# Eighteen score units of the first cross-attention batch, computed in the last iterations of self-attention

**Profiler page.** The page is one execution under the profiler, slowest core; times in us unless marked ns, Lnnn a source line. Parts: engine busy times, 40 slices in busy tenths (PEclk is TensorE's granted clock), DMA queues, the critical chain, the costliest instruction groups (busy, mean ns, idle before and its releaser), DMA issues. The chain is left out here.

```text
span 1189.8 us, 52719 instructions
## 1 busy us (share of the span) xinstructions
PE 1151.4 (97%) x23164; PEld 821.6 (69%) x23164; DVE 799.1 (67%) x2090; ACT 538.0 (45%) x764; POOL 382.9 (32%) x773
## 2 busy tenths in 40 slices
PE   6999899999999999999999999999997999999997
PEld 3566488888888888888888888888884545445443
DVE  3699578888888888888888888788852131514224
ACT  1455155555555555555555555555552231212110
POOL 2576423222322322232223223222301442434343
PEclk9999699999999999999999999999997999999999
DMA  8500045455544454455545445444300000000000
GB/s 242 141 6 2 2 124 144 130 145 171 159 134 137 138 146 138 142 144 154 140 132 147 132 132 145 134 135 132 83 4 1 1 1 1 16 1 8 8 5 28
DMA packets 90833, 112.53 MB, mean 95 GB/s; under 512 B 10429, under 2 KB 89469, under 8 KB 90621
## 3 DMA queue, kind: packets, MB, share of 16 engines
q1 hardware_dynamic: 90620, 109.30, 32.5%
HBM read 107.45 MB, written 1.84 MB: 92 GB/s over the span
## 5 line engine op out<-in xcount | busy, mean ns | idle before, releaser
L830 DVE TENSOR_REDUCE mx<-ps 112x1 f32<-112x500 f32 (+1 forms) x768 | 487.5, 655 | 125.3 <-PE ps L712 119.1
L951 ACT ACTIVATE probsT<-ps 125x1008 f32<-125x1008 f32 (+1 forms) x384 | 376.0, 979 | 322.3 <-PE ps L755 322.3
L712 PE MATMUL ps<-ctxT,qbd 32*112 32x500 f32 x1536 | 456.8, 637 | 3.3 <-POOL qbd L625 2.2
L742 PE MATMUL ps<-qbd,ctxT 32*125 32x112 f32 x6144 | 440.5, 281 | 0.0
L742 PEld LDWEIGHTS ps<-qbd,ctxT 32*125 32x125 f32 x6144 | 370.1, 184 | 1.3 <-issue 0.5
L775 PEld LDWEIGHTS ps<-probsT,ctx_ones 125*32 125x32 f32 x12288 | 174.3, 109 | 90.0 <-issue 90.0
L775 PE MATMUL ps<-probsT,ctx_ones 125*32 125x56 f32 x12288 | 231.4, 216 | 1.6 <-issue 1.6
L755 PE MATMUL ps<-mT,sel_masked 32*125 32x504 f32 (+1 forms) x768 | 180.7, 464 | 0.0
L712 PEld LDWEIGHTS ps<-ctxT,qbd 32*112 32x112 f32 x1536 | 133.4, 173 | 44.9 <-DVE mx L830 10.8
L635 POOL TENSOR_TENSOR nm_split<-nm,unit 112x4 fp32r<-112x4 f32 x64 | 13.2, 206 | 456.9 <-DVE nm L841 456.9
L1424 DVE TENSOR_TENSOR gated<-silu,ps 128x448 f32<-128x448 f32 (+1 forms) x48 | 29.8, 621 | 137.5 <-ACT silu L1329 137.4
(11 more groups left out here) (134 smaller groups left out, 1046.0 us busy)
## 6 DMA issues: line engine op xcount, KB each, us to landing
ctxT<-in_ctxT SPq DMA_DIRECT2D x192, 250.0 KB, 4.8
ctxN<-in_ctx SPq DMA_DIRECT2D x32, 1500.0 KB
xT<-in_xT SPq DMA_DIRECT2D x4, 448.0 KB, 6.8
X<-in_x SPq DMA_DIRECT2D x2, 896.0 KB
out<-out_rows SPq DMA_DIRECT2D x32, 56.0 KB
w<-in_w13T SPq DMA_DIRECT2D x1, 1536.0 KB, 7.8
b<-in_b13T SPq DMA_DIRECT2D x8, 96.0 KB, 3.5
w<-in_w2T SPq DMA_DIRECT2D x1, 640.0 KB, 5.6
```

Of the source, the lines that this page charges most:

```text
L712: nc.tensor.matmul(ps[0:PR, bank, 0:UN], qbd[rows, npar, k, :, :].rearrange("p h n -> p (h n)"), cT[rows, npar, k, u * UN:(u + 1) * UN], s ...
L742: nc.tensor.matmul(ps[0:KT, 2 * (h % 2) + j, o + t * PR:o + (t + 1) * PR], cT[rows, par, k, at:at + KT], qbd[rows, par, k, :, :].rearrange ...
L830: nc.vector.reduce_max(mx[:, p, u:u + 1], ps[0:PR, bank, 0:free], AX.X).then_inc(s_mx, 1)
L951: nc.scalar.activation(pT[:, h % 6, :, 0:cols], ps[0:KT, bank:bank + 2, 0:cols], ACT.Exp).then_inc(s_ex, 1)
```

**Starting point.**

| What | us |
| --- | --- |
| median of 3 runs (lowest, highest) | 1190.25 (1189.92, 1193.0) |
| the profiled execution, and its span | 1191.62, span 1189.8 |
| VectorE busy from 90 to 100 us, in self-attention | 9.72 of 10 |
| first instruction of the cross-attention block (POOL L613) | 127.08 |
| memset of half of ctx_ones on POOL (L679), one of two | 2.66 |
| first transposed scores of the body (L742) | 145.81 |
| the two steps of the 55-column maximum (L832) | 0.20 and 0.08 |
| granted TensorE clock, 110 to 126 us | 1.00 |
| granted TensorE clock, 126 to 128 us, 128 to 154 us | 0.67, 0.50 |
| matmul of one unit (L712), mean from 112 to 150 us; mean over the kernel | 1.087; 0.637 |

**Computes.**

```python
x = layernorm(x + self_attention(x))      # rope, causal, one shared key and value head
x = layernorm(x + cross_attention(x, ctx, ctx))
x = layernorm(x + feed_forward(x))        # 8 experts, top 2, low-rank additions

def cross_attention(q, k, v):             # per batch
    scores = einsum('bhqd,bhkd->bhqk', qh, kh) / sqrt(16)
    causal = ki <= qi + (1500 - 56)
    scores = where(causal, scores, -10000.0)
    attn = softmax(scores)
    return einsum('bhqk,bhkd->bhqd', attn, vh)
```

**Change tried.** The 18 units (half rounds h = 3 to 11, two units each), their maxima, the first `largest`, `split`, turn and placement of the maxima move into self-attention's block. TensorE and VectorE take four units in each of the iterations 16 to 19 and two in iteration 20, in the banks 0 to 3, which held self-attention's scores. The queries of batches 0 and 1 are built on GpSimd in iteration 13; the constants are copied by VectorE in iteration 1; the small memsets go to the start of the program. What cross-attention's block does on GpSimd first is the memset of half of ctx_ones, for which TensorE waits before the body; the other half and that of aT come in the body. The rows of the output share the storage of X1T.

```diff
 # TensorE, self-attention
+                def first_scores(h):
+                    for j in range(PG):
+                        n = PG * (h - LEAD) + j
+                        if n < 4:
+                            pe.wait_ge(s_sb, GR - 1 + n // 2)
+                        else:
+                            hh = LEAD + (n - 4) // PG
+                            pe.wait_ge(a["unit_max"], maxima(job(1, hh)[0], j + 1) - 2 * maxima(HR))
+                        unit_scores(nc, a, pe, -1, 1, h, j, n % 4)
...
+                    h = LEAD + 2 * (i - GR)
+                    if LEAD <= h < HR:
+                        first_scores(h)
                     if 0 <= i - 3 < GR:
                         attend(i - 3)
+                    if LEAD <= h < HR - 1:
+                        first_scores(h + 1)
                     if 0 <= i - 5 < GR:
                         turn_rows(i - 5)
+                pe.wait_ge(s_x1t, GR * KD)
+                pe.wait_ge(a["sel_ready"], 3)
+                turn_split(nc, a, pe, 0, True)
 # VectorE, self-attention
-                for i in range(GR + 4):
+                def first_maxima(h):
+                    for j in range(PG):
+                        unit_maximum(nc, a, dve, -1, 1, h, j, (PG * (h - LEAD) + j) % 4)
+                        if h == LEAD + HR // 2 and j == 0:
+                            largest_of(nc, a, dve, 0, 0)
...
+                for i in range(GR + 5):
+                    h = LEAD + 2 * (i - GR)
                     if 0 <= i - 4 < GR:
                         moments(i - 4)
                     if 0 <= i - 1 < GR:
                         total(i - 1)
                     if i < GR:
                         maximum(i)
+                    if LEAD <= h < HR:
+                        first_maxima(h)
                     if 0 <= i - 4 < GR:
                         apply(i - 4)
                     if i < GR:
                         shift(i)
+                    if LEAD <= h < HR - 1:
+                        first_maxima(h + 1)
+                    if i == 1:
+                        cross_constants()
 # ScalarE, self-attention, at the end
+                act.wait_ge(a["sel_ready"], 1)
+                place_turned(nc, a, act, 0, 0)
 # GpSimd, self-attention, in the loop and at the end
+                    if i == GR - 3:
+                        pool.wait_ge(s_x1t, KD)
+                        batch_queries(nc, a, pool, 0, 0)
+                        batch_queries(nc, a, pool, 1, 1)
+                split_largest(nc, a, pool, 0, 0)
 # GpSimd, cross-attention
                 def body(i, first, last):
-                    split(i, 1)
+                    split_largest(nc, a, pool, i, 1)
+                    if first:
+                        nc.gpsimd.memset(cX[:, 1, :, :, DH:2 * DH], 1.0).then_inc(s_one, 1)
+                        nc.gpsimd.memset(aT[:], 1.0).then_inc(s_one, 1)
...
-                queries(0, 0)
-                queries(1, 1)
-                nc.gpsimd.memset(aT[:], 1.0).then_inc(s_one, 1)
-                for par in range(2):
-                    nc.gpsimd.memset(cX[:, par, :, :, DH:2 * DH], 1.0).then_inc(s_one, 1)
-                split(0, 0)
+                nc.gpsimd.memset(cX[:, 0, :, :, DH:2 * DH], 1.0).then_inc(s_one, 1)
 # TensorE, cross-attention
-                pe.wait_ge(s_sel, 3)
-                for h in range(LEAD, HR):
-                    if h == MU[1]:
-                        turn_max(-1, 1, h)
-                    for j in range(PG):
-                        maxima_scores(-1, 1, h, j)
-                pe.wait_ge(s_one, 3)
+                pe.wait_ge(s_one, 1)
                 body(0, True, False)
 # VectorE, cross-attention
-                for h in range(LEAD, HR):
-                    for j in range(PG):
-                        maximum(-1, 1, h, j)
-                        if h == LEAD + HR // 2 and j == 0:
-                            largest(0, 0)
```

More of the change, by code:

```diff
@@ L379, in _, with cross_constants @@
                 nc.vector.tensor_copy(causal[:], C("causal")).then_inc(s_r, 1)
-                for i in range(GR + 4):
+                def first_maxima(h):
[3 more added lines that the diff above has]
+                            largest_of(nc, a, dve, 0, 0)
+                def cross_constants():
+                    s_sel = a["sel_ready"]
+                    nc.vector.tensor_copy(a["shift_rows"][:], C("shift_rows")).then_inc(s_sel, 1)
+                    nc.vector.tensor_copy(a["sel_masked"][:], C("sel_low").to_broadcast([P, KT])).then_inc(s_sel, 1)
+                    nc.vector.tensor_copy(a["ident_rounded"][:], cst[0:PR, 0:PR]).then_inc(s_sel, 1)
+                    nc.vector.tensor_copy(a["mx2"][:, :, NU + 1], C("row_start", PR).to_broadcast([PR, NP])
+                                          ).then_inc(s_sel, 1)
+                    dve.wait_ge(s_sel, 4)
+                for i in range(GR + 5):
+                    h = LEAD + 2 * (i - GR)
                     if 0 <= i - 4 < GR:
@@ L480, in _ @@
                 nc.gpsimd.memset(pn[:], 0.0).then_inc(s_z, 1)
+                s_k, nh = a["fill_ready"], a["nm_split"]
+                nc.gpsimd.memset(nh[:].bitcast(F32), 0.0).then_inc(s_k, 1)
+                nc.gpsimd.memset(a["unit"][:], 1.0).then_inc(s_k, 1)
+                pool.wait_ge(s_k, 2)
+                for c, part in ((2, -8192.0), (3, MASKED + 8192.0)):
+                    nc.gpsimd.memset(nh[:].bitcast(F32).rearrange("p (r c) -> p r c", c=32)[:, :, c:c + 1],
+                                     part).then_inc(s_k, 1)
+                pool.wait_ge(s_k, 4)
                 pool.wait_ge(s_z, 3)
@@ L500 @@
 PIECES = 6
+UB, O = 4, 7
+MC = 2 * PG * T
 def half_round(h):
@@ L534, with cross_buffers @@
 PLACE = {unit: n for n, unit in enumerate(UNITS)}
+AHEAD = PG * (HR - LEAD)
+def cross_buffers(nc, ctx, a):
+    for n, shape, dt in (("qbd", [P, 2, KD, 2, T], F32), ("mx2", [PR, NP, NU + 2], F32), ("junk", [PR, PG, TAIL], F32),
+                         ("nm2", [PR, RG], F32), ("nm_split", [PR, P], F32R), ("mT", [P, KD, RG * PR + 2 * T], F32R),
+                         ("shift_rows", [P, 1], F32), ("sel_masked", [P, KT], F32R), ("ident_rounded", [PR, PR], F32R),
+                         ("unit", [P, 1], F32)):
+        a[n] = ctx.enter_context(nc.sbuf_tensor(n, shape, dt))
+    for n in ("qbd_ready", "fill_ready", "sel_ready", "unit_scored0", "unit_scored1", "unit_max", "nm_ready", "nm_high",
+              "nm_low", "m_turned", "mT_ready"):
+        a[n] = ctx.enter_context(nc.semaphore(n))
@@ new lines, in unit_scores @@
+def unit_scores(nc, a, pe, i, par, h, j, bank):
+    q, npar, k, rr, u = job(par, h)
+    if rr == 0 and u == 0 and j == 0:
+        pe.wait_ge(a["s_cT"][npar][k], (i + q // (2 * HR) + 1) * 16 * NU)
+        if k == 0:
+            pe.wait_ge(a["qbd_ready"], (i * 2 + q // HR) * KD + KD)
+    r = PG * rr + j
+    rows = slice(32 * r, 32 * r + 32)
+    nc.tensor.matmul(a["ps"][0:PR, bank, 0:UN], a["qbd"][rows, npar, k, :, :].rearrange("p h n -> p (h n)"),
+                     a["cT"][rows, npar, k, u * UN:(u + 1) * UN], start=True, stop=True
+                     ).then_inc(a[f"unit_scored{j}"], 1)
@@ new lines, in unit_maximum @@
+def unit_maximum(nc, a, dve, i, par, h, j, bank):
+    q, npar, k, rr, u = job(par, h)
+    ps, mx = a["ps"], a["mx2"]
+    p = RG * k + PG * rr + j
+    dve.wait_ge(a[f"unit_scored{j}"], i * 2 * HR + q + 1)
+    free = UN if u < NU - 1 else UN - TAIL
+    if u == NU - 1 and i * 2 * HR + q >= NU:
+        dve.wait_ge(a["unit_max"], i * 2 * maxima(HR) + maxima(q - NU, j + 1))
+    nc.vector.reduce_max(mx[:, p, u:u + 1], ps[0:PR, bank, 0:free], AX.X).then_inc(a["unit_max"], 1)
+    if u == NU - 1:
+        lo, hi = CONST["tail"]
+        nc.vector.tensor_tensor_reduce(a["junk"][:, j, :], ps[0:PR, bank, free:UN], a["cst"][0:PR, lo:hi], 1.0, -3.0e38,
+                                       ALU.add, ALU.max, mx[:, p, NU:NU + 1]).then_inc(a["unit_max"], 1)
@@ new lines, in largest_of, with batch_queries @@
+def largest_of(nc, a, dve, i, m):
+    k = m % KD
+    dve.wait_ge(a["unit_max"], i * 2 * maxima(HR) + (m + 1) * maxima(HR) // 2)
+    if i * 4 + m > 0:
+        dve.wait_ge(a["nm_low"], i * 4 + m)
+    nc.vector.tensor_reduce(a["nm2"][:], a["mx2"][:, RG * k:RG * k + RG, :], AX.X, ALU.max,
+                            negate=True).then_inc(a["nm_ready"], 1)
+def batch_queries(nc, a, pool, n, par):
+    lo, hi = CONST["head2"]
+    for k in range(KD):
+        nc.gpsimd.tensor_tensor(
+            a["qbd"][:, par, k, :, :], a["X1T"][:, k:k + 1, bass.ds(n * T, T)].to_broadcast([P, 2, T]),
+            a["cst"][:, lo:hi].unsqueeze(2).to_broadcast([P, 2, T]), ALU.mult).then_inc(a["qbd_ready"], 1)
@@ new lines, in split_largest @@
+def split_largest(nc, a, pool, i, m):
+    nm, unit = a["nm2"], a["unit"]
+    pool.wait_ge(a["nm_ready"], i * 4 + m + 1)
+    if not (isinstance(i, int) and i * 4 + m == 0):
+        pool.wait_ge(a["m_turned"], i * 4 + m)
```

(90 more changed lines are left out.)

**Predicted.** VectorE bounds the drain: 125.9 + 13.9 - 3.7 = 136.1 us; with border 0.4 and memset 2.66 the body begins near 139.2, 6.6 earlier. About 1 more, less 0.6, nets 7: 1183.3 us, range 1179.5 to 1188.0 (8 in 10).

**Effect.** Change in run time: -1.1%.

| What | before | changed |
| --- | --- | --- |
| median of 4 runs (lowest, highest), us | 1191.2 (1189.92, 1193.0) | 1178.49 (1177.94, 1178.83) |
| ratio, with its 95% interval | | 0.9892 (0.9875 to 0.9909) |
| span of the profiled execution | 1189.8 | 1176.8 |
| last VectorE operation of self-attention's drain ends | 125.86 | 133.49 |
| first transposed scores of the body begin | 145.81 | 136.81 |

The kernel is faster by 1.1%, 12.7 us; 7 us were forecast. Behind it the distance between two executions wanders by one to three us, in single steps that come at other places in each execution; the last exponential has 12.21.

What follows compares the result with a forecast made beforehand.

Steps and rivals of the forecast that it cites:

- That the change takes away a stretch in the path and costs VectorE's time in the drain: Start of cross-attention: 19.9 us between self-attention's last VectorE work and the body's scores are acted on; VectorE bounds the drain.
- The price of the 18 maxima: Self-attention's drain: 18 maxima at 0.68 us cost 12.2, six short ones of 0.28 another 1.7, together 13.9 us.
- 3.7 us of idle time that it fills: Self-attention's drain, 118 to 126 us: VectorE's idle 3.7 us is filled by the maxima, so work ends near 136.1.
- The 6.8 us for which VectorE idled before 14 of the maxima: Units' old stretch in cross-attention: matmul and maximum wait for each other, shown by VectorE's 6.8 us idle before 14 maxima.
- The memset of 2.66 us in the path: Border before the body: TensorE now waits for one memset of 2.66 us, after 0.4 us of border.
- The clock, low again at the body's start: Body's start: TensorE idles some 5 us, clock low again at a like cost; staying up would gain 2 to 3 us.
- About 1 us more in the first half round: Body's first half round: its unit had to wait for a bank, so about 1 us more is gained.
- 0.6 us lost by queries and constants in busy iterations: Self-attention: queries and constants put into iterations where VectorE is 97% busy take 0.6 us off the gain.
- The way to the other side: Body: clock stays at 0.50 for 27 us from its fall, doubling about 10 us of work; kernel ends near 1194 us.

**Why the direction was right and the size wrong.**

The main cause of the measured 12.7 us is the move of the 18 units (the first batch's score matmuls of 112 x 500, each with its maximum) out of a stretch of their own. There, in cross-attention, they took 17.2 us (128.61 to 145.81, with the last two maxima still to come) at a granted clock of 0.50 (1.2 GHz), TensorE and VectorE waiting for each other over three banks. In the drain of self-attention (its last iterations, which start no new group) they lengthen VectorE's work by 7.6 us (its last operation ends at 133.49 instead of 125.86), at a clock of 1.00 (2.4 GHz). With everything of the change but this move the kernel took 1189.11 us against 1191.22. The sixth exponential of cross-attention's steady body comes 12.8 us earlier by the change. Counted from one write of normed rows near 112 us in each execution, 2.3 of them were there without the move, and the move brings the other 10.5. Where the 12.8 us lie: 7.8 at the start of the body by the units and 2.7 in the body's first five half rounds, where the clock was low for a shorter time (both from the comparison with the kernel without the move); 1.2 by queries and constants prepared early; 1.2 by a collision of VectorE and GpSimd that no longer happens; less 0.1, which the first five half rounds took longer in the kernel without the move.

Against the forecast of 7 us, 5.8 of these 12.8 were missed: 2.4 at the start of the body (6.6 forecast, 9.0 measured), 1.6 in the first five half rounds (1.0 and 2.6), 0.6 of a loss that did not come, and 1.2 of the collision.

- **That the change takes away a stretch in the path and costs VectorE's time in the drain:** right. With each moved maximum taken twice VectorE's last one ended 9.3 us later and the kernel took 1188.95 us. The drain is bound by VectorE.
- **The price of the 18 maxima, 13.9 us:** the step that failed first; the term was too large by 2.9 us. It took the mean duration of a maximum, 0.68 us, as its cost, and added 0.28 for each of six short ones. Back to back, a maximum of 500 elements starts 0.585 us after another one, as the doubled ones show, and one of 445 elements with its short steps takes 0.66 (two of them ran from 121.09 to 122.41). So the whole is 11.0 us (12 at 0.585 and 6 at 0.66), not 13.9. The forecast added the price to the old end of VectorE's work, 125.9, and took off 3.7 us of idle time that it fills. With 11.0 that gives 133.2; the drain ended at 133.5, not at 136.1. With the border and the memset, 3.3 us, the body began at 136.8 instead of the forecast 139.2.
- **The 6.8 us for which VectorE idled before 14 of the maxima, read as TensorE and VectorE waiting for each other:** read too widely. 3.07 of them were the wait for the first unit of the block, and 0.84 stood before a maximum of the body. The forecast's sum does not use the term.
- **The memset of 2.66 us in the path:** right. TensorE's first weight load of the body waited 4.00 us, and the memset's end released it.
- **The clock, low again at the body's start "at a like cost":** half right, and the second step that failed. It did fall, at about 133.5, when TensorE had run out of work; it waited for the memset until 136.8. But it was back 3.5 us into the body, not 8. From the first transposed scores to the fifth exponential the kernel before took 11.1 us, the changed one 8.5, and one with spare matmuls that kept the clock up over that wait 7.1. Staying up is worth 1.4 us there, where the forecast gave 2 to 3. The lengths go with the low time in the body: 8.2 us of it, 11.1; 7.2 us (in the kernel before with one memset moved), 10.6; 6.0 us (with spare matmuls only ahead of the units), 10.0; 3.5 us, 8.5; none, 7.1.
- **About 1 us more in the first half round, whose unit no longer waits for a bank:** this term did not hold. With the clock at 1.00 these half rounds took 7.05 us with the units at their old place and 7.06 with them moved, so the place alone changes nothing there. The whole 2.6 us follow the clock.
- **0.6 us lost by queries and constants in busy iterations:** did not come. VectorE's writes of the normed rows stand within 0.04 us of their old times from 51 to 112 us, though VectorE does 1.6 us more from 30 to 111 (70.41 against 68.78).
- **Not seen at all:** the collision. Before, the first causal mask (two copies of VectorE into the probabilities) took 1.65 us, while GpSimd copied context into ctx_ones. In the change the postponed memset stands beside it, and it took 0.47. With the memset postponed alone in the kernel before, the sixth exponential gained 1.18 us on the fifth. The Trainium skill has the rule for it ("SBUF — State Buffer", section "Who interferes with whom"): a VectorE instruction with two SBUF inputs contends with a GpSimd instruction that reads SBUF, not with one that only writes it. The rows agree: the mask reads two tiles, the copy reads and the memset does not, 1.65 against 0.47 us.
- **The way to the other side, 1194 us, with the clock low for 27 us from its fall:** it did not come; the clock was low for 6.8 us. The 27 us are no fixed time: they were 27.3 in the kernel before and in the one without the moved units, 17.1 with the gaps ahead of the units filled by spare matmuls, and 6.8 in the changed one. In the kernel with the filled gaps the units began at a clock of 1.00; it fell after four us of them and stayed at 0.50 until about 149.1, 6.0 us into the body.

How the 7.8 us at the start of the body divide into hiding (work put into idle time of the drain) and clock stays open. By the pace of the first six units at the higher clock (0.65 us each against 1.0) some 5.0 us of the old stretch were the half clock, an estimate. Then up to 7.7 of the 10.5 us that the move brings may be the clock, these 5.0 and the 2.7 in the body, and 2.8 the hiding. That hiding is the larger part is not shown. No kernel held the clock over bare units: spares among them stood in their way (the stretch took 14.85 us), and without them it fell.

**What to carry to other kernels.**

A stretch with one kind of work that two engines hand to each other can cost twice: by the waits, and by the clock, which can fall in it and stay low into what follows. Put such work among the idle slots of a phase that drains, price it by the distance between two starts in a full stretch of that engine and not by the mean duration of one, and look at what the shift brings beside it: a memset that was hidden can come into the path, and a collision of two engines can go or come. When two profiled executions are compared at a milestone, count from a common row ahead of the edit: here they differed there by up to 1.5 us, and without it half of a body start that was 2.3 us earlier would have been put down to the edit.

**What the runs showed of the hardware.**

- TensorE shown as busy did not keep the clock. In the kernel before it was busy 2.00 of 2 us in each row from 130 to 146 us, at 0.50. With the gaps ahead of the units filled, the clock fell from 1.00 to 0.50 at about 132 us with TensorE shown at 2.00 of 2 before and after. The Trainium skill ("TensorE: Matmul & The Clock Gate", section "What's actually happening") says that the clock follows how busy TensorE has been. The hole of the changed kernel agrees: the clock was 0.50 from 133.5 to 140.3 us with it, and 1.00 with the hole filled. For the units the busy share that the profile shows does not tell the clock. What these units lack was not isolated.
- The weights of a TensorE matmul of another shape, put between two pairs of units, were loaded 0.75 us after the loads ahead of them, as the pair's matmuls ended, at a clock of 1.00, each of nine times. The profile shows no other cause for the wait. TensorE's matmuls show no gap there; one such spare put the next unit off by 0.4 us.
- A maximum of 112 x 500 elements read from PSUM is recorded with 0.67 us and starts 0.585 us after the one ahead of it, at a granted TensorE clock of 1.00 as of 0.50.
- The same collision as with the mask shows in self-attention: the operation that writes the normed rows took 1.19 us beside GpSimd's p_norm and 0.48 where GpSimd was idle, in both kernels.
- Executions differ by single stalls of 0.3 to 2 us at other places of the body each time, and by up to 1.5 us in the start of self-attention, whatever the edit. Counted from a row near 112 us, the distance at the sixth exponential agrees with that of the medians for the kernel without the moved units (2.27 and 2.3 us) and for the changed one (12.76 and 12.7).
